# A two-layer transformer kernel: the second layer as one flow of rounds over four batches

## What was changed

The second layer becomes one written flow of rounds without a loop, 21 of them. In round i each engine works on stages of four batches or more: the first MLP of batch i+2, the split and the maxima of i+1, the scores and exponentials of i, the end of the attention and the second MLP of i-1 (its last steps at i-2). `QT` has no zero padding: two heads lie in the two halves of the rows, and each score matmul takes 64 rows and the bank of its head. The mask is added by two matmuls of 64 rows per tile instead of one of 128. One reduction and one exponential take a pair of heads in two banks. The six banks 2 to 7 are a ring of three pairs in a written order of uses, and bank 0 and 1 serve the MLP and the outputs. Q halves are copied out by ACT and K halves by DVE. Constants and the first weights are fetched before the last stores of the first layer, and x comes in batch by batch.

```diff
+            begin_next(sp)
...
+        def begin(sp):
...
+            for n in range(2):
+                weights(sp, n, n)
+
+        build_attn_a(*FIRST_LAYER.pop(), begin)
+
+        XS = 8
+        X = sb("b_x", [P, XS, NC, D])
...
+        MAX_ITEMS = [(3, k, 1) for k in range(4)] + [(2, k, 1) for k in range(4)] + [(1, k, 2) for k in (0, 2)] + [(0, 0, 4)]
         NMAX = len(MAX_ITEMS)
...
+        AHEAD, BEHIND = 3, 2
+
+        RING_ORDER = (("scores", -1, 23), ("max", 0, 19), ("scores", 0, 0), ("scores", 0, 1), ("scores", 0, 2), ("max", 0, 20),
+                      ("max", 0, 21), ("scores", 0, 3), ("split", 1, 0), ("split", 1, 1), ("scores", 0, 4), ("split", 1, 2),
+                      ("split", 1, 3), ("max", 1, 0), ("max", 1, 1), ("scores", 0, 5), ("max", 1, 11), ("shift", 0, 1),
...
+        def uses(order):
+            return [(kind, i + ahead, k) for i in range(-AHEAD, B + BEHIND) for kind, ahead, k in order if 0 <= i + ahead < B]
+
+        ring, main, side = uses(RING_ORDER), uses(MAIN_ORDER), uses(SIDE_ORDER)
+        pair_of = {use: 2 + 2 * (n % 3) for n, use in enumerate(ring)}
+        user_before = {use: use_ for users, turns in ((ring, 3), (main, 1), (side, 1)) for use_, use in zip(users, users[turns:])}
+
...
-            with eng.Fori(1, B - 2) as i:
-                iteration(mlp, attn, i, (i * 2, i + 1, 0), (i * 2 + 1, i - 1, 1), (i * 2 + 2, i + 2, 0))
...
+        def flow(iteration):
+            for i in range(-AHEAD, B + BEHIND):
+                def stage(ahead, do, *args):
+                    if 0 <= i + ahead < B:
+                        do(i + ahead, *args)
+                iteration(stage, i)
...
+            def keep_split(b, k):
+                b0 = pair_of["split", b, k]
+                dve.wait_ge(s_st, b * 4 + k + 1)
+                nc.vector.tensor_copy(split_rows(b, k), split_bank(b0)).then_inc(s_stc[k], 1)
+
+            def maximum(b, half_, x):
+                c, hp, np_ = MAX_ITEMS[x]
+                w, h = (c + 1) * P, HB // 2 * half_ + 2 * hp
+                b0 = score_bank(b, half_, x)
+                dve.wait_ge(s_S[half_], b * NMAX + x + 1)
+                S = ps[:, b0:b0 + 2, 0:np_ * w].rearrange("p b (h w) -> p b h w", w=w)
+                nc.vector.tensor_reduce(nm[:, 0, c, h:h + 2 * np_].rearrange("p (h b) -> p b h", b=2), S,
+                                        AX.X, ALU.max, negate=True).then_inc(s_Sc[half_], 1)
+
...
+            def keep_split(b, k):
+                b0 = pair_of["split", b, k]
+                act.wait_ge(s_st, b * 4 + k + 1)
+                nc.scalar.activation(split_rows(b, k), split_bank(b0), ACT.Copy).then_inc(s_stc[k], 1)
...
+            def probabilities(b, n_):
+                hp, k = n_ // NTI, n_ % NTI
+                G = hp // 2
                 w = sum(x[2] for x in T_ITEMS[k])
-                act.wait_ge(s_T, i * (HB * NTI) + (n_ + 1))
-                nc.scalar.activation(PT[:, h // HG % 2, h % HG, PT_AT[k]:PT_AT[k] + w], ps[:, head_bank(n_), 0:w],
+                b0, h = pair_of["scores", b, n_], 2 * hp % HG
+                if n_ % (2 * NTI) == 0 and b * NHG + G >= 2:
+                    act.wait_ge(s_pv, b * NHG + G - 1)
+                act.wait_ge(s_T, b * NT_B + n_ + 1)
+                nc.scalar.activation(PT[:, G % 2, h:h + 2, PT_AT[k]:PT_AT[k] + w], ps[:, b0:b0 + 2, 0:w],
                                      ACT.Exp, scale=float(DB) ** -0.5).then_inc(s_Tc, 1)
...
+                stage(1, keep_split, 3)
+                stage(2, mlp_keep_attn, 0)
+                stage(-1, output_rows)
+                stage(0, probabilities, 5)
+                stage(2, mlp_gelu, 0, 0)
+                stage(-2, mlp_gelu_out, 1)
+                stage(2, mlp_gelu, 0, 1)
+                stage(2, mlp_gelu, 0, 2)
+                stage(0, shift, 1)
+                stage(2, mlp_gelu, 0, 3)
+                stage(0, probabilities, 6)
+                stage(0, probabilities, 7)
+                stage(0, probabilities, 8)
+                stage(0, probabilities, 9)
+                stage(2, mlp_keep_down, 0)
+                stage(0, probabilities, 10)
+                stage(0, probabilities, 11)
...
+                stage(0, probabilities, 16)
+                stage(-1, mlp_keep_attn, 1)
+                stage(0, probabilities, 17)
+                stage(-1, mlp_gelu, 1, 0)
+                stage(2, keep_norm)
+                stage(-1, mlp_gelu, 1, 1)
+                stage(2, keep_v, 0)
...
+                stage(0, probabilities, 21)
+                stage(-1, mlp_gelu, 1, 2)
+                stage(1, shift, 0)
+                stage(-1, mlp_gelu, 1, 3)
...
+            def wait_bank(*use):
+
+                if use in user_before:
+                    pe.wait_ge(*read_out(*user_before[use]))
...
+            def maximum(b, half_, x):
+                c, hp0, np_ = MAX_ITEMS[x]
+                w, b0 = (c + 1) * P, score_bank(b, half_, x)
+                if x == 0:
+                    for k in range(2):
+                        pe.wait_ge(s_stc[2 * half_ + k], b + 1)
+                wait_bank("max", b, half_ * NMAX + x)
+                each = [(4 * half_ + hp0 + k, a, k * w, b0 + a) for k in range(np_) for a in range(2)]
+                for hp, a, at, bank in each:
+                    rows = head_rows(a)
+                    nc.tensor.matmul(ps[:, bank, at:at + w], QT[rows, b % 2, hp, cols_of(c)], KT[rows, b % 2, hp, 0:w],
+                                     start=(at == 0), stop=False, skip_group_check=True)
+                for r in range(2):
+                    for hp, a, at, bank in each:
+                        rows = head_rows(a)
+                        last = nc.tensor.matmul(ps[:, bank, at + c * P + HROW * r:at + w], idh[rows, r, :], maskb[rows, r, HROW * r:],
+                                                start=False, stop=(r == 1), skip_group_check=True)
+                last.then_inc(s_S[half_], 1)
...
+            def scores(b, n_):
+                hp, k = n_ // NTI, n_ % NTI
+                b0 = pair_of["scores", b, n_]
+                if n_ % (NT_B // 2) == 0:
+                    pe.wait_ge(s_mq[2 * n_ // NT_B], 32 * b + 32)
+                wait_bank("scores", b, n_)
+                for m, (j, at, w) in enumerate(T_ITEMS[k]):
+                    for a in range(2):
+                        rows = head_rows(a)
+                        nc.tensor.matmul(ps[:, b0 + a, at:at + w], KT[rows, b % 2, hp, cols_of(j)], QT[rows, b % 2, hp, j * P:N],
+                                         start=(m == 0), stop=False, skip_group_check=True)
+                for m, (j, at, w) in enumerate(T_ITEMS[k]):
+                    for r in range(2):
+                        for a in range(2):
+                            rows = head_rows(a)
+                            last = nc.tensor.matmul(ps[:, b0 + a, at:at + HROW * (r + 1)], idh[rows, r, :], maskTb[rows, r, 0:HROW * (r + 1)],
+                                                    start=False, stop=(r == 1), skip_group_check=True)
+                last.then_inc(s_T, 1)
```

More of the change, by code:

```diff
@@ L761, in mlp_attn_mlp_layers @@
[L761 to L772 removed]
+        s_h, s_hc, s_yT, s_yTc = (sem(n) for n in ("h", "hc", "yT", "yTc"))
@@ L776, in mlp_attn_mlp_layers @@
-        OVERLAP = 12
-        MLP_AT = {1: 2, 2: 3, 4: 4, 5: 5, 6: 6, 7: 7, 9: 8, 10: 9, 11: 10, 12: 11, 14: 12}
         T_ITEMS = (((0, 0, 512),), ((1, 0, 384), (3, 384, 128)), ((2, 0, 256),))
         NTI = len(T_ITEMS)
+        NT_B = HB // 2 * NTI
         PT_AT = (0, 512, 1024)
         KEY_AT = {0: 0, 1: 512, 3: 896, 2: 1024}
-        block = ctx.enter_context(nc.Block())
[L786 to L850, removed]
@@ new lines, in uses @@
+        def uses(order):
[3 more added lines that the diff above has]
+        user_before = {use: use_ for users, turns in ((ring, 3), (main, 1), (side, 1)) for use_, use in zip(users, users[turns:])}
+        RUNS = [(m, b) for kind, b, m in main if kind == "rows"]
@@ new lines, in mlp_attn_mlp_layers, with read_out @@
+        run_of = {run: n for n, run in enumerate(RUNS)}
+        def read_out(kind, b, k):
+            if kind == "scores":
+                return s_Tc, b * NT_B + k + 1
+            if kind == "max":
+                return s_Sc[k // NMAX], b * NMAX + k % NMAX + 1
+            if kind == "shift":
+                return s_mTc[k], b + 1
+            if kind == "norm":
+                return s_xnTc, b + 1
+            if kind == "qkv":
+                return s_rp, b * 2 + k + 1
+            if kind == "split":
+                return s_stc[k], b + 1
+            if kind == "rows":
+                return s_xlTc, run_of[k, b] + 1
+            if kind == "attn":
+                return s_xac, run_of[k, b] + 1
+            if kind == "up":
+                return s_hc, run_of[k // NF, b] * NF + k % NF + 1
+            if kind == "down":
+                return s_yTc, run_of[k, b] + 1
+            if kind == "next":
+                return s_pre, run_of[k, b] + 1
```

(219 more changed lines are left out.)

814 lines of the change are left out of this document (366 added, 448 removed).

## The program it belongs to

```python
    x = x + _L0_attn_a_ref(_layernorm(x, axis=-1), ...)
    x = x + _L0_ffn_ref(_layernorm(x, axis=-1), ...)
    x = x + _L0_attn_b_ref(_layernorm(x, axis=-1), ...)
...
        attn = jnp.einsum('bqhd,bkhd->bhqk', Q, K) * scale
        causal = jnp.tril(jnp.ones((S, S), dtype=bool))[None, None]
        attn = jnp.where(causal, attn, jnp.asarray(NEG_INF, attn.dtype))
        attn = jax.nn.softmax(attn, axis=-1)
        out = jnp.einsum('bhqk,bkhd->bqhd', attn, V).reshape(B, S, dim)
        return out @ w_proj + b_proj
...
        g = x_attn.reshape(MICRO_BATCHES, E, tpe, Dx)
        h = jax.nn.gelu(jnp.einsum('metd,edf->metf', g, w1) + b1[None, :, None, :], approximate=False)
        y = jnp.einsum('metf,efd->metd', h, w2) + b2[None, :, None, :]
        out = jax.nn.gelu(y @ next_w + next_b, approximate=False)
...
    x = x + _L0_ffn_ref(_layernorm(x, axis=-1), ...)
    return x
```

## The kernel as it stood

| what | before |
|---|---|
| time, median of 3 runs (us) | 2779.32 (2775.32 to 2784.14) |
| the profiled execution (us), its span | 2777.32, 2775.5 |
| granted TensorE clock, mean | 0.977 |
| PE busy | 2502.9 us (90%) |
| DVE busy | 1908.7 us (69%) |
| ACT busy | 1600.1 us (58%) |
| POOL busy | 1058.0 us (38%) |

### One profiled run, no edit

One profiled execution on the slowest core, in us unless ns is written; L12 is line 12 of the kernel. 1 busy time (PEld: TensorE's weight loads), 2 busy tenths in 40 slices (PEclk: granted clock), 3 DMA queues, 4 the chain that ended last, 5 costly groups with the idle time before them and its releaser, 6 DMA issues. The chain is left out here.

```text
span 2775.5 us, 101964 instructions
## 1 busy us (share of the span) xinstructions
PE 2502.9 (90%) x44225; PEld 1640.7 (59%) x44225; DVE 1908.7 (69%) x3466; ACT 1600.1 (58%) x2243; POOL 1058.0 (38%) x728
## 2 busy tenths in 40 slices
PE   6999999999999899999984899999999999999977
PEld 4767777667677667677762455555555555455543
DVE  5777777777777767777753667676666666776752
ACT  5656666566666556666632556555566555655544
POOL 5665666556566556565631011111111111111100
PEclk9999999999999999999986999999999999999998
DMA  1000000000000000000003000000000000000000
GB/s 46 13 12 12 14 12 12 13 12 13 13 13 12 13 12 12 12 13 14 9 6 96 9 21 20 20 15 20 12 20 20 20 12 20 20 20 16 20 5 9
DMA packets 66957, 47.09 MB, mean 17 GB/s; under 512 B 7675, under 2 KB 60454, under 8 KB 66598
## 3 DMA queue, kind: packets, MB, share of 16 engines
q1 hardware_dynamic: 66598, 41.69, 5.3%
HBM read 32.50 MB, written 8.39 MB: 15 GB/s over the span
## 5 line engine op out<-in xcount | busy, mean ns | idle before, releaser
L1081 DVE TENSOR_REDUCE b_nm<-b_ps 128x2 f32<-128x1024 f32 (+6 forms) x432 | 394.3, 943 | 50.3 <-PE b_ps L1388 45.3
L1254 ACT ACTIVATE b_PT<-b_ps 128x512 f32<-128x512 f32 (+1 forms) x768 | 351.4, 530 | 68.6 <-PE b_ps L1432 67.3
L509 PE MATMUL a_ps<-a_wqkv,a_xnT 128*128 128x512 f32 x768 | 380.7, 619 | 2.3 <-issue 1.7
L382 POOL TENSOR_TENSOR a_rc<-a_rc,a_rn 128x1024 f32<-128x1024 f32 x128 | 304.2, 2377 | 31.7 <-DVE a_rn L286 31.7
L339 DVE TENSOR_TENSOR a_mem<-a_ps,a_mem 128x1040 f32<-128x1040 f32 x128 | 158.9, 1241 | 184.8 <-PE a_ps L587 184.8
L1385 PE MATMUL b_ps<-b_KT,b_QT 128*128 128x512 bf16 (+3 forms) x1024 | 229.5, 304 | 36.4 <-DVE b_nm L1081 19.3
L1429 PE MATMUL b_ps<-b_QT,b_KT 128*128 128x512 bf16 (+3 forms) x1024 | 242.1, 306 | 20.3 <-DVE b_nm L1081 13.3
L533 PE MATMUL a_ps<-a_mem,a_sT 64*32 64x65 f32 x16384 | 213.7, 226 | 27.5 <-issue 23.4
L1165 POOL TENSOR_TENSOR b_x<-b_x,b_fo 128x512 f32 (+1 forms) x32 | 40.5, 1265 | 486.6 <-ACT b_fo L1205 486.6
L533 PEld LDWEIGHTS a_ps<-a_mem,a_sT 64*32 64x32 f32 x16384 | 178.8, 105 | 60.4 <-issue 44.8
L509 PEld LDWEIGHTS a_ps<-a_wqkv,a_xnT 128*128 128x128 f32 x768 | 132.4, 192 | 110.9 <-issue 98.9
(11 more groups left out here) (161 smaller groups left out, 5311.0 us busy)
## 6 DMA issues: line engine op xcount, KB each, us to landing
b_w<-in_L_ffn_w_dram SPq DMA_DIRECT2D x64, 256.0 KB, 3.0
a_xin<-in_L_attn_a_x_dram SPq DMA_DIRECT2D x64, 64.0 KB
a_xres<-in_L_attn_a_x_dram SPq DMA_DIRECT2D x64, 64.0 KB
x_dram<-a_xout SPq DMA_DIRECT2D x64, 64.0 KB
out_dram<-b_x SPq DMA_DIRECT2D x16, 256.0 KB, 2.3
a_wqkv<-in_L_attn_a_w_qkv_dram SPq DMA_DIRECT2D x4, 256.0 KB, 5.6
b_QT<-b_mT SPq DMA_DIRECT2D x64, 12.0 KB
a_wqkv<-in_L_attn_a_w_qkv_dram SPq DMA_DIRECT2D x1, 512.0 KB, 4.6
```

Of the source, the lines that this page charges most:

```text
L382: nc.gpsimd.tensor_tensor(r, r, rn[:, i, :], ALU.add).then_inc((s_qr, s_kr)[i], 1)
L509: last = nc.tensor.matmul(ps[:, b0 + j, :], xnT[:], wq[:, c:c + 512], start=True, stop=True)
L1081: nc.vector.tensor_reduce(nm[:, 0, c, h:h + nh].rearrange("p (b h) -> p b h", b=banks), S, AX.X, ALU.max, negate=True).then_inc(s_Sc, 1)
L1254: nc.scalar.activation(PT[:, h // HG % 2, h % HG, PT_AT[k]:PT_AT[k] + w], ps[:, head_bank(n_), 0:w], ACT.Exp, scale=float(DB) ** -0.5).the ...
```

## Timing with the edit

| what | before | after |
|---|---|---|
| time, median (us) | 2777.32 (4 runs, 2769.53 to 2784.14) | 2599.62 (4 runs, 2593.05 to 2606.03) |
| the profiled execution, its span (us) | 2777.32, 2775.5 | 2606.03, 2604.0 |
| PE, DVE, ACT busy (us) | 2502.9, 1908.7, 1600.1 | 2373.7, 1871.2, 1673.0 |

A forecast was written before the change was run, and what follows sets the result against it. It took the second layer to be held by TensorE in turn with the readers of its banks. Work starting near 1470 us, 15 rounds of 64 (960), filling about 85 and draining 60 give 2575 us, range 2470 to 2690.

The forecast's parts named there:

- the two halves run at once: Second layer's score and mask matmuls: 64 score and 128 mask pairs cost 16 to 18 us; PE falls to about 59.
- a round follows TensorE and takes 64 us: Second layer's steady round: stages of different batches overlap, so the round follows PE at about 59 plus ring waits: 64 us.
- ScalarE rises to about 48 us a round with some eight table loads: ACT in the second layer: alternating Gelu and Exp adds six table loads of 1.28 us, nearly 8 us, from 44.
- the paired exponentials save 4 us of ScalarE: Second layer's exponentials: 48 become 24 of about 1.02 us for 1,024 columns, 21 us instead of 25.
- the weights fetched early take about 17 us off the start: Start of the second layer: issue and landing were 11.6 and 5.4 us; the layer starts its work near 1470.
- filling and draining cost 85 and 60 us beside 15 rounds: Ends of the second layer's flow: filling about 85 us and draining 60, beside 15 equivalent rounds of 64, 960 us.
- The rival in the prediction: Second layer: row halves do not overlap, engines wait on fixed order; round 80 us, about 2,815 us; chance of slower 0.10.

## Review

### Why the prediction was right, and where it was not

The main cause of the 178 us is that the score and mask matmuls of two heads run at once on the two halves of TensorE's rows, in a kernel whose round TensorE sets. With the whole flow kept, but both heads on one half and with the columns of the old kernel, the time was 2729.31 us and TensorE busy 99.4%; with the halves in use it is 2599.62. That is 130 of the 178 us (127 by the ratios to the kernel before). The other 48 are what the written flow of four batches and the rest bring together: the old order left TensorE idle some 6.4 of 76.85 us a batch, the flow with the same stream leaves 0.4 of 72.26. The halves without the flow were not tried. In the old order a saving on TensorE counted for less (without the masks 6.0 us less of it took 3.7 us off a batch), so taken first the halves would likely have had a smaller share.

- **That the two halves run at once, and that this takes TensorE from about 69 to 59 us a batch.** Right in kind, and near in size: PE busy went from 70.5 to 62.2 us, a saving of 8.3 where 10 were forecast. Putting both heads on one half cost 8.2 us a round. Two scores of 512 columns start at most 0.02 us apart and let the masks begin 0.23 us later; on one half it is 0.44 us. The Trainium skill, page "TensorEngine Tiling (Array Packing)", section Tiling Modes, says that different tiles can load weights and multiply in parallel; for the matmuls this trace agrees, with those two numbers.
- **That a round follows TensorE and takes 64 us.** It took 64.02, and that it was met so closely is luck: the forecast was 59 us of TensorE and 5 of waits, and the round holds 62.2 of PE busy and 1.8 of idle time, so two misses of some 3 us cancelled. That TensorE sets the round is borne out: with the Gelus made plain copies it was busy without a gap and the round 61.29 us, so at most 2.7 us of a round are waits for the table loads.
- **That ScalarE rises to about 48 us a round with some eight table loads.** It rose to 50.1 us (469.14 of 600 us, times 64.02), with 7.9 loads of 1.283 us. They were taken to be off the path; a part is on it: without them the kernel took 2563.62 us, 36 less.
- **That the paired exponentials save 4 us of ScalarE.** From before to after they went from 25.2 to 20.8 us a round (busy time of the exponentials), as forecast. But in the new flow the pairing itself is worth 1.4 us of ScalarE, as single exponentials in a row overlap, and next to no time: with one exponential for each head the kernel took 2607.97 us and a round 64.33.
- **That the weights fetched early take about 17 us off the start.** This step failed. From the first layer's last output to the first copy of the attention's normalised rows it took 48.7 us before and 49.8 after. The 11.6 us of issue and 5.4 of landing did leave the chain, but two memsets of VectorE, 5.2 and 3.5 us, came onto it: in the new flow TensorE waits for all fills before its first MLP, and `va` to be cleared is three times as large. The rows for that MLP were ready at 1484.0 us and TensorE began at 1497.4, so moving the fills would bring at most 13.4 us, an estimate that no run tried.
- **That filling and draining cost 85 and 60 us beside 15 rounds.** As a sum this was sound; the two were not measured apart. The profiled span of 2604.0 is 29 us above the forecast 2575: 12.8 come from the later end of the first layer in that profile, about 18 from the start, and some 2 are gained back by the rounds with their filling and draining.

The rival in the prediction, that the halves do not run at once, the engines wait on each other's order and the round is 80 us, did not occur: the round was 64.02 us.

### What to carry to other kernels

When a matmul's data are padded with zeros to fill the rows, put two of them into the halves of the rows, each with its own bank: in a kernel that TensorE sets, 8 of 72 us a round came from that alone. Overlap of stages pays only as much as the bounding engine was idle, here 6 us of 77, but it makes a saving on that engine count: of 6.0 us that TensorE was spared in the old order 3.7 came off the batch, of the 9.7 that the halves spared it in the flow 8.2. After the bound has moved, look at what is next: without the table loads the round stopped at 61.3 us with TensorE busy all the time, and without the masks at 61.2 us with TensorE busy 94% and ScalarE on the chain. One-time fills can stand in the way of data that are ready (here for 13.4 us); to put them on an idle engine or earlier was not tried here.

### What the runs showed of the hardware that was not expected

A matmul on one row half started ahead of matmuls on the other half that stood before it in the program. With all matmuls of one head issued before those of the other, two scores of 512 columns still lay in 0.40 us together, although two masks of the first head, which began only 0.23 us later, stood between them in the program. In a tile with two scores a head the second head's first score did come later, 0.24 us after the first head's. The time rose by 42 us, not by the 130 that the use of one half alone cost. What lets a later score of one half pass earlier masks of the other, and how many, was not tried.

Exponentials in a row on ScalarE overlap: 300 of them, 603 ns each, filled 160.3 us and not 180.9. So a saving that is summed up from single durations is too large where they stand in a row.
